# Skip term and residual as matmuls with a diagonal, their results taken out by ScalarE

## The edit

The skip term becomes a matmul with skip_scale on a diagonal, the first of the PSUM group of the out projection; the residual becomes a matmul with the identity, the first of the projection's group. VectorE's two kinds of operation on the results are gone; ScalarE copies the first result out, and the second with the bias added, at the same steps of its own list.

```diff
+            nc.vector.tensor_scalar(k["skipd"][:, :], k["ident"][:, :], k["skip"][:, :], None, ALU.mult)
...
-        YG_DVE, OUT_DVE, REL_DVE, EP_DVE, EQ_DVE = 3, 6, 10, 14, 15
+        YG_DVE, REL_DVE, EP_DVE, EQ_DVE = 3, 10, 14, 15
+        OUT_ACT, EP_ACT, EQ_ACT = 6, 14, 15
...
@@ TensorE
             def out(g, i, rel):
                 need(pe, yg_ready, g + 1)
-                in_Q(q_no("out", i, rel), [(k["w_out"][:, m, :], yg[:, m, :]) for m in range(NM)])
+                skipped = xn[rel // KT % 2][:, rel % KT, HALO:]
+                in_Q(q_no("out", i, rel), [(k["skipd"][:, :], skipped)] + [(k["w_out"][:, m, :], yg[:, m, :]) for m in range(NM)])
...
             def proj(I, j, o):
                 need(pe, yn_ready, KT * (I + 1))
-                return [(k["w_proj"][:, c, o * P:(o + 1) * P], y2[j][:, c, :]) for c in range(KT)]
+                pe.wait_ge(xr_ld, 16 * (I + 1))
+                return [(k["ident"][:, :], xr[:, o, :])] + [(k["w_proj"][:, c, o * P:(o + 1) * P], y2[j][:, c, :]) for c in range(KT)]
...
@@ ScalarE
+            def out(i, rel):
+                number, j, c = q_no("out", i, rel), rel // KT % 2, rel % KT
+                act.wait_ge(Q_ready, number + 1)
+                A(y2[j][:, c, :], bQ[:, :], ACT.Copy).then_inc(Q_free, 1)
+
+            def post(ready, free, number, bank, o):
+                act.wait_ge(ready, number + 1)
+                A(xr[:, o, :], bank[:, :], ACT.Identity, bias=k["pb"][:, o:o + 1]).then_inc(free, 1)
...
             def extra(i, ch, s, first, last):
                 j, c = ch // KT, ch % KT
+                if c >= 2 and has_ln2(first, ch):
+                    if s == EP_ACT:
+                        post(P_ready, P_free, p_no("e", i, ch), bP, 2 * (c - 2))
+                    if s == EQ_ACT:
+                        post(Q_ready, Q_free, q_no("e", i, ch), bQ, 2 * (c - 2) + 1)
...
+                    if before and s == OUT_ACT:
+                        out(i, ch - 1)
...
@@ VectorE
-            def out(i, rel):
-                number, j, c = q_no("out", i, rel), rel // KT % 2, rel % KT
-                dve.wait_ge(Q_ready, number + 1)
-                stt(out=y2[j][:, c, :], in0=xn[j][:, c, HALO:], scalar=k["skip"][:, :], in1=bQ[:, :],
-                    op0=ALU.mult, op1=ALU.add).then_inc(Q_free, 1)
...
-            def post(ready, free, number, bank, I, o):
-                dve.wait_ge(ready, number + 1)
-                if o == 0:
-                    dve.wait_ge(xr_ld, 16 * (I + 1))
-                stt(out=xr[:, o, :], in0=bank[:, :], scalar=k["pb"][:, o:o + 1], in1=xr[:, o, :],
-                    op0=ALU.add, op1=ALU.add).then_inc(free, 1)
```

More of the change, by code:

```diff
@@ L771, in _ @@
             LAST = BODIES - 1
+            out(LAST, CH - 1)
             square(Q_free, q_no("e", LAST, CH), y2[1], 1, sq2_ready)
@@ L775, in _ @@
                 affine(y2[1], nm2_ready, NI, c, yn_ready)
+            for c in (2, 3):
+                post(P_ready, P_free, p_no("e", LAST, CH + c), bP, 2 * (c - 2))
+                post(Q_ready, Q_free, q_no("e", LAST, CH + c), bQ, 2 * (c - 2) + 1)
         @block.vector
@@ L839, in positive @@
                         op0=ALU.add, op1=ALU.max).then_inc(free, 1)
-            def post(ready, free, number, bank, I, o):
-                dve.wait_ge(ready, number + 1)
-                if o == 0:
-                    dve.wait_ge(xr_ld, 16 * (I + 1))
-                stt(out=xr[:, o, :], in0=bank[:, :], scalar=k["pb"][:, o:o + 1], in1=xr[:, o, :],
-                    op0=ALU.add, op1=ALU.add).then_inc(free, 1)
             def extra(i, ch, s, first, last):
                 j, c = ch // KT, ch % KT
[L850 to L859, removed]
+                if s == EP_DVE and c == 0 and has_ln1(last, ch):
+                    centre(P_ready, P_free, p_no("e", i, ch), bP, xn[1 - j])
+                if s == EQ_DVE and c == 0 and has_ln2(first, ch):
+                    centre(Q_ready, Q_free, q_no("e", i, ch), bQ, y2[1 - j])
             def body(i, first, last):
@@ L872, in body @@
                         gated(g - 1, i, ch - 1, g + 1)
-                    if before and s == OUT_DVE:
-                        out(i, ch - 1)
                     if after and s == REL_DVE:
@@ L884, in _ @@
             gated(NG - 1, LAST, CH - 1, NG)
-            out(LAST, CH - 1)
             centre(Q_ready, Q_free, q_no("e", LAST, CH), bQ, y2[1])
-            for c in (2, 3):
-                post(P_ready, P_free, p_no("e", LAST, CH + c), bP, NI - 1, 2 * (c - 2))
-                post(Q_ready, Q_free, q_no("e", LAST, CH + c), bQ, NI - 1, 2 * (c - 2) + 1)
         @block.gpsimd
@@ L1767, in constants @@
         "sel": sb("sel", [P, NPAIR, P]), "both": sb("both", [P, HALF]), "ddiag": sb("ddiag", [P, NM, P]),
-        "ident": sb("ident", [P, P]), "mean": sb("mean", [P, P]), "eps": sb("eps", [P, 1]),
+        "ident": sb("ident", [P, P]), "skipd": sb("skipd", [P, P]), "mean": sb("mean", [P, P]), "eps": sb("eps", [P, 1]),
         "cb": sb("cb", [P, NM]), "dtb": sb("dtb", [P, NM]),
```

## What the kernel has to compute

```python
xn = layer_norm(xf, norm_g, norm_b)
chunks = xn.reshape(B, L, 4, D_MODEL).transpose(2, 0, 1, 3).reshape(4 * B, L, D_MODEL)
ym = mamba(chunks, ...)                 # ends in einsum('bld,od->blo', y * silu(z), out_proj_w)
ym = ym + skip_scale * chunks
y = ym.reshape(4, B, L, D_MODEL).transpose(1, 2, 0, 3).reshape(B, L, C)
y = layer_norm(y, norm_g, norm_b)
y = jnp.einsum('blc,oc->blo', y, proj_w) + proj_b
...
x = x + that                            # the residual
```

## Baseline

| | |
|---|---|
| time before, median of 3 runs | 11962.42 us (11959.52 to 11984.6) |
| the profiled execution's own time | 11956.88 us |
| its span | 11955.0 us |
| busy over the span | PE 9845.2, DVE 9508.0, ACT 6411.5, POOL 8406.4 us |
| busy from 400 to 8300 us (7900 us, in the scan stage) | PE 6455.79, DVE 7152.44, ACT 5484.08, POOL 6953.83 us |

### Its profile

The page is one execution under the profiler, slowest core; times in us unless marked ns, Lnnn a source line. Parts: engine busy times, 40 slices in busy tenths (PEclk is TensorE's granted clock), DMA queues, the critical chain, the costliest instruction groups (busy, mean ns, idle before and its releaser), DMA issues. The chain is left out here.

```text
span 11955.0 us, 134021 instructions
## 1 busy us (share of the span) xinstructions
PE 9845.2 (82%) x33444; PEld 4443.4 (37%) x33444; DVE 9508.0 (80%) x9136; ACT 6411.5 (54%) x9994; POOL 8406.4 (70%) x4310
## 2 busy tenths in 40 slices
PE   3888888888888888888888888886899899889897
PEld 1222222222222222222222222222666666666664
DVE  5989999888999999999999998997566555555554
ACT  3776667766667766777667677664222222222221
POOL 3888888888888988888888889886233333333333
PEclk8899999999999999999999999998999999999998
DMA  5333433333333334433443333343000000000000
GB/s 162 91 98 89 108 98 96 90 98 97 99 98 98 92 94 105 102 91 94 99 99 101 95 98 96 91 105 95 14 21 20 19 22 18 22 18 22 19 19 17
DMA packets 517769, 899.93 MB, mean 75 GB/s; under 512 B 63736, under 2 KB 196128, under 8 KB 514720
## 3 DMA queue, kind: packets, MB, share of 16 engines
q1 hardware_dynamic: 516896, 890.04, 29.2%
HBM read 545.87 MB, written 75.50 MB: 52 GB/s over the span
## 5 line engine op out<-in xcount | busy, mean ns | idle before, releaser
L956 POOL TENSOR_TENSOR hc<-h,cq 128x1024 f32<-128x1024 f32 x2048 | 4800.0, 2360 | 779.1 <-DVE h L814 608.6
L704 ACT ACTIVATE dA<-dt,A 128x512 f32<-128x512 f32 x4096 | 2782.0, 687 | 2325.1 <-DVE h L814 2289.3
L814 DVE TENSOR_TENSOR_SCAN h<-dA,state,dbx 128x512 f32<-128x512 f32 x3072 | 3731.6, 1266 | 282.4 <-ACT dA L704 280.3
L564 PE MATMUL yp<-hc,both 128*64 128x512 f32 x8192 | 2249.4, 645 | 962.8 <-POOL hc L956 961.9
L796 DVE TENSOR_TENSOR dbx<-u,bB 128x1024 f32<-128x1024 f32 x1536 | 1871.2, 1218 | 355.3 <-PE bB L554 217.5
L564 PEld LDWEIGHTS yp<-hc,both 128*64 128x64 f32 x8192 | 451.6, 139 | 2538.7 <-POOL hc L956 1650.0
L814 DVE TENSOR_TENSOR_SCAN h<-dA,state,dbp 128x512 f32<-128x512 f32 x1024 | 1255.3, 1267 | 91.2 <-POOL dbp L946 91.2
L946 POOL TENSOR_TENSOR dbp<-u,bq 128x1024 f32<-128x1024 f32 x512 | 1206.6, 2357 | 154.4 <-DVE h L814 92.7
L554 PE MATMUL bB<-dbc,sel 128*128 128x512 f32 x2048 | 1290.7, 715 | 3.3 <-DVE dbx L796 3.3
L1709 POOL TENSOR_TENSOR a_xf<-a_xf,a_rs 128x2048 f32<-128x2048 f32 x32 | 144.6, 4520 | 1137.1 <-ACT a_rs L1395 1137.1
L468 PE MATMUL bP<-xc,w_xp 128*128 128x512 f32 x512 | 370.1, 863 | 485.8 <-ACT xc L660 485.8
(11 more groups left out here) (243 smaller groups left out, 15710.3 us busy)
## 6 DMA issues: line engine op xcount, KB each, us to landing
cq<-cd SPq DMA_DIRECT2D x1024, 256.0 KB, 4.1
bq<-cd SPq DMA_DIRECT2D x1024, 128.0 KB, 4.2
dt<-dt SPq DMA_DIRECT2D x512, 256.0 KB, 4.4
u<-u SPq DMA_DIRECT2D x512, 256.0 KB, 4.8
xs<-in_x_dram SPq DMA_DIRECT2D x16, 2048.0 KB, 8.1
xn<-in_x_dram SPq DMA_DIRECT2D x32, 1024.0 KB, 5.4
xr<-in_x_dram SPq DMA_DIRECT2D x32, 1024.0 KB, 5.4
x<-xr SPq DMA_DIRECT2D x32, 1024.0 KB, 5.7
```

What stands on the lines that cost most here:

```text
L564: ins = mm(yp[m * HALF:(m + 1) * HALF, s % 2, :], k["both"][:, :], hc[s % HR][:, m, :], start=False, stop=(s >= NS - 2))
L704: A(dA[:, m, :], dt2[q][:, s % 2, m, :], ACT.Exp, scale=k["A"][:, s % 2 * NM + m, s // 2:s // 2 + 1]).then_inc(dA_ready, 1)
L814: nc.vector.tensor_tensor_scan(h[s % HR][:, m, :], dA[:, m, :], src[:, m, :], start, ALU.mult, ALU.add).then_inc(scan_done, 1)
L956: tt(hc[s % HR][:, :, :], h[s % HR][:, :, :], cq[part % 2][:, kk % CPAIRS, :].unsqueeze(1).broadcast_to([P, NM, T]), ALU.mult).then_inc(hc ...
```

## A guess before measuring

VectorE was taken to pace the scan stage, about 8,300 of 11,955 us. With the skip half gaining 51 us and the residual half about nothing, the prediction was 11,915 us, range 11,825 to 11,995.

## On the chip

Run time went up by 0.79%.

The kernel became slower: 12060.38 us median (12054.28 to 12064.52, 4 runs) against 11960.97 us in the same comparison, a ratio of 1.0079 with a 95% interval of 1.0063 to 1.0095. The profiled execution has a span of 12058.0 us, 103.0 us more than before.

A forecast was written before the change was run, and what follows sets the result against it.

The forecast's parts named there:

- the price of TensorE's added matmuls: Scan stage, TensorE: 256 float32 matmuls of 128x512 at about 0.87 us each, on an engine said not to be full.
- 0.8 us in one place where a residual is added: At one chunk's end, odd projection, eviction (0.6 us) and decay (0.69 us) start the scan near 4192.6, 0.8 us later.
- up to 164 us for 256 operations of 0.64 us: Scan stage, VectorE: the spacing of 128 skip and 128 residual operations removed, if all of it came back.
- The residual half at about nothing.: Scan stage: 128 x 0.64 us gained on VectorE, about as much given back waiting for projection, eviction and decay.
- 0.4 us of 0.64 for the skip half, 51 us gained.: Scan stage: ScalarE idle over a microsecond there, TensorE's projection mostly done; 128 x 0.4 = 51 us gained.
- The strongest way to the other side: Every residual pair costs 0.8 us, 64 x 0.8 = 51 us, skip evictions held up too: 12,013 us; slower had 0.18.

The follow-up runs named there:

- the residual half alone: Kernel before with only the residual's identity matmul on TensorE and its eviction with bias on ScalarE, skip added by VectorE: 12040.91 us, ratio 1.0052.
- the skip half alone: Kernel before with only the skip's diagonal matmul on TensorE and its eviction on ScalarE, residual added by VectorE: 11986.77 us, ratio 1.0007.
- the constant alone: Kernel before plus only the skip diagonal's tile, never read, and the one VectorE instruction that fills it: 11974.64 us, ratio 1.0006.

## Review

### Why the prediction was wrong

**The main cause.** The step that failed is the price of TensorE's added matmuls. The prediction said that the engine isn't full, charged their delay only as 0.8 us in one place where a residual is added, and let the operations that VectorE saves balance it. But the 256 matmuls, put in the middle of TensorE's queue, cost 147 us: with the matmuls in place and VectorE still taking both results out, the scan stage took 8215.0 us instead of 8067.7. TensorE is busy 82% of the span, but near the end of a chunk it isn't free: it gets GpSimd's product of step 11 late, then has the sum, a spread and two projections of 3.6 us with one more sum between them, and then the next chunk's convolutions. With an identity matmul of 0.87 us at the head of each projection the second of them ended 11.9 us behind the start of that sum, where it had ended 10.2 us behind it, and whoever needs the result waits. With the identity matmuls of the residual moved only to the idle time before that product, the count unchanged, 92 of the 147 us came back, and VectorE's waits for these projections fell from 176.5 to 11.4 us. This was shown with VectorE taking the results out; whether it brings as much where ScalarE takes them out was not run. The constant and its instruction alone made the scan stage 13.7 us longer, which is not clear of the scatter between runs of one kernel (19 to 41 us), and the granted clock from 400 to 8300 us was 0.92 before and after.

**Where VectorE's saved time went.** The prediction counted up to 164 us for 256 operations of 0.64 us, and kept 51 us of it. VectorE's busy time in the scan stage did fall by 148.1 us. But against the kernel in which VectorE still takes the results out, the full change is only 6 us shorter in the scan stage, no more than the scatter. Between these two kernels the 176.5 us that VectorE waited for residual projections are gone, but it waits 432.0 us for decays where it was 231.3, and 165.0 us for the copy of u where it was 53.6: 312 us more against 176.5 less, an increase of 136 us (with the waits for bB, 270.5 against 252.9, 153 us), which is about what the operations had been worth.

**"The residual half at about nothing."** This was mis-sized. Alone it took the scan stage 130.5 us up, and in the full change steps 14 and 15 of the chunks with a residual became 142.8 us longer, as much as the whole loss. The mechanism was foreseen and is in the trace: the odd projection ends late, the eviction and the decay stand behind it, and in the place that the prediction worked out the stretch from step 13 to the next chunk became 1.03 us longer, where 0.8 us was said for it. What was wrong was to take this place for a bad case that good ones would balance: averaged over the loop, steps 14 and 15 lost 0.8 and 0.9 us in the third chunk of each four, and no chunk with a residual gained.

**What wasn't seen at all: the turn of the loop.** In every second block the odd eviction is ScalarE's last work of a loop body. After it ScalarE stood 4.4 to 7.9 us without a cause in the profile, and the step across the turn took 10.33 us instead of 6.19, 4.1 us in each of 14 turns, 58 us. ScalarE had stood there before too, 4.0 to 4.9 us, but from an earlier point, so that part of it lay under the scans. With the residual half alone, the eviction at the same place, it stood 2.0 to 2.9 us and the step took 7.7 us, so the turn made about 21 of that half's 130.5 us. Evicting a step later in the full change brought the step to 5.74 us, yet only 30.6 us of the scan stage's 141.0, since VectorE then waited 378.1 us for the B rows. So the turn was one place where the lateness showed, not its source.

**"0.4 us of 0.64 for the skip half, 51 us gained."** As a sum this failed: with the skip half alone the scan stage was 77.8 us longer. At its own place the gain was there, near to what was said: steps 6 and 7 of all chunks became 46.3 us shorter together, and 50.7 us with the full change. What was put at nothing is what the skip's matmul does behind that place. Step 8 became 34.9 us longer, as VectorE's drive behind its scans waits up to 0.61 us on average for TensorE's spread of B, where it waited 0.03. Step 14 became 95.5 us longer, and VectorE waited 86.2 us for the even residual projections, whose own matmuls were unchanged: what it no longer did at step 6 it stood at step 14.

**The second layer hid part of it.** Outside the scan stage the time fell by 38 us with the change and by 38 to 49 us in every kernel that had added matmuls; with the constant alone it didn't. No step of the prediction had this. Without it the change would have cost 1.2% instead of 0.8% (141.0 of 11955 us). Its cause stays open.

**What held.** VectorE sets the pace (busy 7152 of 7900 us before), its operations cost what was read (0.72 and 0.73 us), and a diagonal matmul costs about 0.87 us (0.85 and 0.96 us from its start to that of the projection behind it). The strongest way to the other side that was named, all the gains used up and each pair of residuals paying, was the right direction; its 12,013 us fell short because it took the 0.8 us of one place for all 64 pairs, where the residual half alone cost 130.5 / 64 = 2.0 us a pair, and charged nothing for the skip's matmuls.

### What to carry to other kernels

A busy share, 82% here, does not say whether an in-order engine is free at the place where work is added: look at what it does from its last wait before the place to the next result that someone waits for, and add work ahead of that wait, not behind it. Moving an operation from the pacing engine to one that feeds it puts every wait of that operation in front of the feed; count the wait (2.3 to 3.5 us here), not the 0.6 us of the operation. And time a change by the stage that it touches: here a stage that no edit touched moved by 38 to 49 us.

### What the runs showed of the hardware that wasn't expected

ScalarE's first instruction behind the turn of a loop started 5.04 us after the last one before it, with no semaphore in the profile to explain it. In the kernel before, such gaps in thirteen turns were 4.0 to 4.9 us, five of them without a cause in the profile; with the residual half alone they were 2.0 to 2.9 us. The DMA view of 4319 to 4325 us in the kernel after has instruction packets in just this time (packets, MB, share of 16 engines):

```profile
q14 instruction: 4, 0.03, 1.7%
q8 instruction: 1, 0.02, 1.1%
```

The Trainium skill, in Runtime: NRT & Kernel Launch, section Instruction fetch mechanics, says that a taken branch whose target is outside what the engine holds must fetch it by DMA before it can go on. The trace fits this, with five instruction packets in the 5.04 us where the whole scan stage has 627, about one in 13 us; that these packets are ScalarE's, or that they caused the standstill, isn't shown, and why the gap was 2.31 us at the same turn with the residual half alone, with three packets in it, stays open.

The second layer's loop takes two units in 218.7 us before, by the starts of one operation in it over twelve turns, and in 215.0 to 215.1 us in all six kernels with added matmuls; with the constant alone it took 219.5. The difference sits at the first VectorE operation of the loop, which has an idle time without a cause in the profile: eight of them before, and eight after in a stretch of as many units, make

```profile
DVE a_rec L1542 <- issue: 33.3, 8, 4.5
...
DVE a_rec L1541 <- issue: 15.5, 8, 2.1
```

The source of this loop is the same in all of them. What differs is the length of the programs ahead of it, above all TensorE's; whether that is the reason wasn't tried and stays open.
